# Second product with the adjacency: state blocks as weights, 512 adjacency columns streamed at once

**Profile.** How to read it: one execution, slowest core, us unless ns; L and a number is a source line. 1 busy time by engine, 2 the same in 40 slices (tenths; PEclk the granted TensorE clock), 3 DMA queues, 4 the chain that set the end, 5 groups by cost and what they waited for, 6 DMA issues and landing times. The chain is left out here.

```text
span 3000.6 us, 40413 instructions
## 1 busy us (share of the span) xinstructions
PE 1985.0 (66%) x12784; PEld 1557.7 (52%) x12784; DVE 2141.0 (71%) x6330; ACT 1423.5 (47%) x2383; POOL 1366.9 (46%) x850
## 2 busy tenths in 40 slices
PE   2878768888888768999999999540221253556400
PEld 2778726666667637888888887510221141214300
DVE  3898858888888638888888888638988355436642
ACT  1343338888888626766777666110110052313310
POOL 0000008866787605666666545762011137217275
PEclk9998979999999979999999999755665565555555
DMA  8999710000000012333232232520000023103111
GB/s 283 422 425 423 335 5 4 5 5 5 6 7 6 5 51 93 95 91 99 88 96 90 93 98 73 84 59 0 2 2 2 5 56 88 46 30 102 46 51 38
DMA packets 96321, 263.57 MB, mean 88 GB/s; under 512 B 22338, under 2 KB 57348, under 8 KB 83556
## 3 DMA queue, kind: packets, MB, share of 16 engines
q1 hardware_dynamic: 78692, 230.48, 22.1%
q0 software_dynamic: 17408, 30.46, 4.1%
HBM read 241.25 MB, written 19.63 MB: 87 GB/s over the span
## 5 line engine op out<-in xcount | busy, mean ns | idle before, releaser
L1811 POOL TENSOR_TENSOR l_prob<-l_prob,l_logit 128x1024 f32<-128x1024 f32 x256 | 602.1, 2362 | 569.6 <-ACT l_logit L1831 556.8
L1934 PE MATMUL l_acc_ps<-rows,l_turned 128*128 128x129 f32 x4096 | 572.1, 286 | 15.4 <-ACT l_turned L1840 14.6
L1934 PEld LDWEIGHTS l_acc_ps<-rows,l_turned 128*128 128x128 f32 x4096 | 516.0, 197 | 47.0 <-ACT l_turned L1840 40.9
L1840 ACT ACTIVATE l_turned<-l_turn_ps 128x512 f32<-128x512 f32 x512 | 305.6, 597 | 249.2 <-PE l_turn_ps L1923 248.1
L1987 DVE MAX8 l_cand<-l_logit 128x8 f32<-128x128 f32 x2048 | 402.3, 276 | 10.6 <-ACT l_logit L1823 4.8
L1923 PE MATMUL l_turn_ps<-unit_matrix,l_prob 128*128 128x128 f32 x2048 | 319.8, 286 | 82.7 <-POOL l_prob L1811 79.2
L170 PE MATMUL nb_r_ps<-rows,nb_adj_t 128*128 128x129 f32 x2048 | 257.1, 290 | 111.5 <-DMA nb_adj_t<-adj_tiles 111.5
L1923 PEld LDWEIGHTS l_turn_ps<-unit_matrix,l_prob 128*128 128x128 f32 x2048 | 241.8, 146 | 159.8 <-POOL l_prob L1811 113.9
L170 PEld LDWEIGHTS nb_r_ps<-rows,nb_adj_t 128*128 128x128 f32 x2048 | 252.0, 205 | 116.4 <-issue 56.8
L1850 ACT ACTIVATE l_prob<-l_logit,l_neg_top 128x1024 f32<-128x1024 f32 x256 | 292.0, 1144 | 5.5 <-DVE l_neg_top L1995 5.1
L1910 PE MATMUL l_logit_ps<-k_t,q_t 64*128 64x512 f32 x1024 | 276.6, 639 | 10.7 <-ACT l_logit L1823 7.7
(11 more groups left out here) (370 smaller groups left out, 3358.5 us busy)
## 6 DMA issues: line engine op xcount, KB each, us to landing
adj_rows<-adj SPq DMA_DIRECT2D x32, 2048.0 KB, 19.0
nb_adj_t<-adj_tiles SPq DMA_DIRECT2D x64, 1024.0 KB, 14.7
l_adj_t<-adj_tiles SPq DMA_DIRECT2D x128, 512.0 KB, 3.9
xa_dram<-l_out_tile SPq DMA_DIRECT2D x64, 64.0 KB, 3.7
kv_dram<-kv SPq DMA_DIRECT2D x8, 512.0 KB, 2.9
hp_dram<-fl_hp SPq DMA_DIRECT2D x8, 272.0 KB, 2.4
hp<-hp_dram SPq DMA_DIRECT2D x1, 2176.0 KB, 10.4
zx_dram<-rows SPq DMA_DIRECT2D x1, 2048.0 KB, 8.6
```

The lines of the kernel that those rows point to most:

```text
L1811: nc.gpsimd.tensor_tensor(p[:, wide(c)], p[:, wide(c)], mask[:, wide(c)], ALU.mult).then_inc(kept_ready, 1)
L1840: nc.scalar.activation(turned[g % 2][:, :], turn_ps[g % 2][:, :], ACT.Relu, scale=-1.0 if g // 2 < signs else 1.0).then_inc(turn_copied, 1)
L1934: last = nc.tensor.matmul(acc_ps[:, :], turned[g % 2][:, a * P:(a + 1) * P], rows[:, 4 * g + a, :], start=(g == 0 and a == 0), stop=(g == ...
```

**Old kernel.**

| what | value |
|---|---|
| time, median of 3 runs | 2999.96 us (2997.0 to 3003.51) |
| profiled execution: its own time, its span | 3002.69 us, 3000.6 us |
| busy: PE, PEld, DVE | 1985.0, 1557.7, 2141.0 us |
| busy: ACT, POOL | 1423.5, 1366.9 us |
| second R product, PE (L1946) | 258.9 us in 2048 instructions |
| its adjacency loads | 128 of 512 KB, 3.9 us from issue to landing |

**Reference program.**

```python
def _top_p_attention(X, W1, W2, W3):
    q = X @ W1.T @ W2.T;  k = X @ W3.T
    probs = softmax(q @ k.T / TAU)            # (4096, 4096)
    ...                                       # keep the largest probabilities up to mass 0.9
    A = probs * mask
    return A / jnp.maximum(A.sum(-1, keepdims=True), 1e-12)

# layer 0: X is (4096, 128), S = adj is (4096, 4096)
R = S + jnp.eye(N)
R = R / R.sum(-1, keepdims=True)
Z = jnp.zeros_like(X);  Xf = X;  Xa = X
for n in range(2):
    A = _top_p_attention(Xa, W1, W2, W3)
    Xf = R @ Xf                               # the R products
    Xa = A @ Xa
    Z = Z + Xf @ U1[n].T + Xa @ U2[n].T
h = X + Z
...                                           # layer norm of h; then three sparse graph layers over adj
```

**Change tried.** The adjacency is also handed over in a second layout, `adj_wide`, in which the 512 rows of four row tiles lie side by side. Each 128x128 block of `xf` is now the weight, and 512 adjacency columns are streamed through it; 32 such matmuls fill one group of four row tiles, and four more with the unit matrix add the state's own rows (R has the unit matrix in it). A load still holds 512 KB and still comes four times per row tile, now with two wide blocks in it. The result stands turned, features on partitions, and ScalarE copies it once in four tiles as 128x512. In the next phase the second product goes into its U1 product without a turn, the sum and the division over the whole array go, and the reciprocal degree is applied where the result is added to `z`.

```diff
--- before.py
+++ after.py
@@ -414,7 +414,7 @@
     V.drain()
 
 
-def beside_places(nc, adj, columns, rank_dram, perm, first_v, values, ranks, ident, xf1, xf2, rdeg, u1_t, z, zx_dram):
+def beside_places(nc, adj, columns, rank_dram, perm, first_v, values, ranks, ident, xf1, xf2_t, rdeg, u1_t, z, zx_dram):
 
 
 
@@ -434,9 +434,8 @@
         out_ps = [ps(f"out_ps{j}", [P, 4, D]) for j in range(2)]
         rows_gathered, numbered, more_listed, remapped = (
             new_sem(nm) for nm in ("mo_rows_gathered", "mo_numbered", "mo_more_listed", "mo_remapped"))
-        divided, turn_done, turned_sb, multiplied, z_added, z_stored = (
-            new_sem(nm) for nm in ("mo_divided", "mo_turn_done", "mo_turned_sb", "mo_multiplied", "mo_z_added",
-                                   "mo_z_stored"))
+        turn_done, turned_sb, multiplied, z_added, z_stored = (
+            new_sem(nm) for nm in ("mo_turn_done", "mo_turned_sb", "mo_multiplied", "mo_z_added", "mo_z_stored"))
 
         def sync(sp):
             sp.dma_start(number[:, :], columns.partition_broadcast(P)).then_inc(numbered, 16)
@@ -461,28 +460,26 @@
             def turn(g):
                 if g >= 2:
                     pe.wait_ge(turned_sb, g - 1)
-                if g == GROUPS:
-                    pe.wait_ge(divided, 1)
                 for a in range(4):
-                    t = 4 * (g % GROUPS) + a
-                    src = xf1[:, t, 0:D] if g < GROUPS else xf2[:, t, :]
-                    last = nc.tensor.transpose(turn_ps[g % 2][:, a * P:(a + 1) * P], src, ident[:, :])
+                    last = nc.tensor.transpose(turn_ps[g % 2][:, a * P:(a + 1) * P], xf1[:, 4 * g + a, 0:D], ident[:, :])
                 last.then_inc(turn_done, 1)
 
             turn(0)
             for g in range(2 * GROUPS):
-                if g + 1 < 2 * GROUPS:
+                if g + 1 < GROUPS:
                     turn(g + 1)
-                pe.wait_ge(turned_sb, g + 1)
+                if g < GROUPS:
+                    pe.wait_ge(turned_sb, g + 1)
                 if g >= 2:
                     pe.wait_ge(z_added, g - 1)
                 for a in range(4):
-                    last = nc.tensor.matmul(out_ps[g % 2][:, a, :], turned[g % 2][:, a * P:(a + 1) * P],
-                                            u1_t[g // GROUPS], start=True, stop=True)
+                    blk = slice((4 * (g % GROUPS) + a) * P, (4 * (g % GROUPS) + a + 1) * P)
+                    left = turned[g % 2][:, a * P:(a + 1) * P] if g < GROUPS else xf2_t[:, blk]
+                    last = nc.tensor.matmul(out_ps[g % 2][:, a, :], left, u1_t[g // GROUPS], start=True, stop=True)
                 last.then_inc(multiplied, 1)
 
         def scalar(act):
-            for g in range(2 * GROUPS):
+            for g in range(GROUPS):
                 act.wait_ge(turn_done, g + 1)
                 if g >= 2:
                     act.wait_ge(multiplied, g - 1)
@@ -490,17 +487,21 @@
 
         def vector(dve):
             V = nc.vector
-            V.tensor_tensor(xf2[:, :, :], xf2[:, :, :], xf1[:, :, 0:D], ALU.add)
             V.tensor_copy(own_f[:, :], perm[:, 0:1])
-            V.drain()
-            V.tensor_tensor(xf2[:, :, :], xf2[:, :, :], rdeg[:, :].unsqueeze(2).to_broadcast([P, T, D]), ALU.mult
-                            ).then_inc(divided, 1)
             for g in range(2 * GROUPS):
                 if g == GROUPS:
                     V.drain()
-                part = z[:, 4 * (g % GROUPS):4 * (g % GROUPS) + 4, :]
+                first = 4 * (g % GROUPS)
                 dve.wait_ge(multiplied, g + 1)
-                V.tensor_tensor(part, part, out_ps[g % 2][:, :, :], ALU.add).then_inc(z_added, 1)
+                if g < GROUPS:
+                    V.tensor_tensor(z[:, first:first + 4, :], z[:, first:first + 4, :], out_ps[g % 2][:, :, :], ALU.add
+                                    ).then_inc(z_added, 1)
+                else:
+                    for a in range(4):
+                        t = first + a
+                        last = V.scalar_tensor_tensor(out=z[:, t, :], in0=out_ps[g % 2][:, a, :],
+                                                      scalar=rdeg[:, t:t + 1], in1=z[:, t, :], op0=ALU.mult, op1=ALU.add)
+                    last.then_inc(z_added, 1)
             dve.wait_ge(numbered, 16)
             dve.wait_ge(rows_gathered, 16)
             clear_diagonal(V, adj_rows, number, own_f, diag_only)
@@ -1757,11 +1758,12 @@
         sign_ready = sem("sign_ready")
         side_sync, side_gpsimd, side_tensor, side_vector = side(sem, sb, ps)
         if beside is not None:
-            adj_tiles, xf, product = beside
+            adj_wide, xf, product_t = beside
             ADJ = 3
-            QUARTER = T // 4
-            adj_t = [sb(f"adj_t{h}", [P, QUARTER, P]) for h in range(ADJ)]
-            r_ps = ps("r_ps", [P, D])
+            PIECES = 4 * 4
+            BLOCKS = T // PIECES
+            adj_t = [sb(f"adj_t{h}", [P, BLOCKS, CHUNK]) for h in range(ADJ)]
+            r_ps = ps("r_ps", [D, CHUNK])
             adj_loaded = [sem(f"adj_loaded{h}") for h in range(ADJ)]
             adj_used, r_taken = sem("adj_used"), sem("r_taken")
         block = ctx.enter_context(nc.Block())
@@ -1774,8 +1776,9 @@
             def load_adj(n):
                 if n >= ADJ:
                     sp.wait_ge(adj_used, n - ADJ + 1)
+                piece = n % PIECES
                 sp.dma_start(adj_t[n % ADJ][:, :, :],
-                             adj_tiles[n // 4, :, (n % 4) * QUARTER:(n % 4 + 1) * QUARTER, :]
+                             adj_wide[n // PIECES, :, piece * BLOCKS:(piece + 1) * BLOCKS, :]
                              ).then_inc(adj_loaded[n % ADJ], 16)
 
             def store(t):
@@ -1865,10 +1868,10 @@
                 nc.scalar.copy(raw[t % 2][:, :], acc_ps[:, :]).then_inc(raw_ready, 1)
 
             def take_r(t):
-                if beside is None or t >= T:
+                if beside is None or t >= T or t % 4 != 3:
                     return
                 act.wait_ge(adj_used, 4 * (t + 1))
-                nc.scalar.copy(product[:, t, :], r_ps[:, :]).then_inc(r_taken, 1)
+                nc.scalar.copy(product_t[:, (t // 4) * CHUNK:(t // 4 + 1) * CHUNK], r_ps[:, :]).then_inc(r_taken, 1)
 
             for c in range(PARTS):
                 take(0, c)
@@ -1939,12 +1942,17 @@
                 if beside is None or t >= T:
                     return
                 n = 4 * t + quarter
-                if quarter == 0 and t >= 1:
-                    pe.wait_ge(r_taken, t)
+                group, piece = n // PIECES, n % PIECES
+                if piece == 0 and group >= 1:
+                    pe.wait_ge(r_taken, group)
                 pe.wait_ge(adj_loaded[n % ADJ], 16 * (n // ADJ) + 16)
-                for b in range(QUARTER):
-                    last = nc.tensor.matmul(r_ps[:, :], adj_t[n % ADJ][:, b, :], xf[:, quarter * QUARTER + b, 0:D],
-                                            start=(quarter == 0 and b == 0), stop=(quarter == 3 and b == QUARTER - 1))
+                for b in range(BLOCKS):
+                    last = nc.tensor.matmul(r_ps[:, :], xf[:, piece * BLOCKS + b, 0:D], adj_t[n % ADJ][:, b, :],
+                                            start=(piece == 0 and b == 0), stop=False)
+                if piece == PIECES - 1:
+                    for a in range(4):
+                        last = nc.tensor.matmul(r_ps[:, a * P:(a + 1) * P], xf[:, 4 * group + a, 0:D], ident[:, :],
+                                                start=False, stop=(a == 3))
                 last.then_inc(adj_used, 1)
 
             for c in range(PARTS):
@@ -2064,7 +2072,7 @@
             V.drain()
             V.tensor_tensor(unresolved[:, :], unresolved[:, :], ties[:, :], ALU.max)
             if beside is not None:
-                dve.wait_ge(r_taken, T)
+                dve.wait_ge(r_taken, T // 4)
             V.drain()
 
 
@@ -2686,18 +2694,18 @@
                     full_rows(nc, f"f{s}", BISECTIONS[s], (w_t[:, 2, :], w_t[0:DA, 3, :]), ident, k_t[0:DA, :], rows,
                               table, order[s], count_i, xa_dram[s], side)
 
-                with nc.sbuf_tensor("xf2", [P, T, D], F32) as xf2:
+                with nc.sbuf_tensor("xf2_t", [D, N], F32) as xf2_t:
                     with nc.sbuf_tensor("turned_lists", [P, T, ROW_LIST], I32) as turned_lists:
                         attention(0, None, plan_beside(nc, ident, rank_i, node_i, degree_order, row_lists, perm,
                                                        turned_lists, ids, values, first_v, rdeg_turned, own_values,
                                                        rest_i))
                     rows_again(0, a["x"], None, None)
                     copy_dram(nc, "xa0", [(rows[:, :, 0:D], node_view(xa_dram[0]))])
-                    attention(1, (a["adj_tiles"], xf1, xf2), ranks_beside(nc, rank_dram, ids, ranks))
```

(4 more changed lines are left out.)

**Outcome.** New time over old: 0.9968, so close to no change.

| | before | after |
|---|---|---|
| time, median | 2998.83 us (9 runs, 2996.42 to 3003.51) | 2988.01 us (9 runs, 2984.22 to 2993.16) |
| ratio to before, 95% interval | | 0.9968 (0.9959 to 0.9977) |
| profiled span | 3000.6 us | 2986.1 us |
| PE busy over the span | 1985.0 us | 1970.9 us |

The kernel is faster by 10.8 us, about half of the 22 us that were forecast. The page of the changed kernel: the R product (L1950, with the unit-matrix matmuls at L1954 beside it) and its loads.

The account below looks back on a forecast made before the run. TensorE's matmuls were taken to bound the second attention phase, VectorE close behind, and GpSimd's issue to end the next phase. 2999.96 - 16 (attention) - 6 (next phase) gave about 2978 us, range 2964 to 2991.

Parts of the forecast that it names:

- the 22 us that were forecast: Whole kernel: gain of 16 us in the second attention phase plus 6 us in the next phase.
- TensorE bounds the second attention phase: Second attention phase: TensorE's matmuls bound the tile, busy 98.5 of 100 us, with VectorE close behind at 86.
- A piece of the product takes 2.05 us narrow and 1.8 us wide, so TensorE saves 0.75 us per tile: R product, second attention phase: 8.2 us per tile narrow, 7.2 wide plus 0.25 unit-matrix share; saves 24 us in 32 tiles.
- The unit-matrix matmuls cost 0.25 us per tile: Second attention phase: the added unit-matrix matmuls take back 0.25 us of TensorE per row tile.
- VectorE's loop limits what can be kept to about 0.5 us per tile, 16 us: Second attention phase: VectorE gives back only the avoidable part of its 0.97 us wait for ScalarE's exponentials, 16 us in all.
- The next phase wins 6 us, because scatters stall under the two whole-array operations: Phase after attention: without two VectorE operations, GpSimd's scatters no longer take 3.76 and 4.23 us instead of 0.97; about 6 us.
- The additions that read PSUM left the scatters at 0.97 us: Phase after attention: small additions applying the degree read PSUM, so scatters beside them stay at 0.97 us.
- The way to the other side, a lower granted clock under wide matmuls: Second attention phase: clock 0.95 instead of 1.00 loses about 38 us, 3016 us; chance of slower by over 0.2% 0.04.

**Why the prediction missed by half.**

The kernel got faster by 10.8 us (ratio 0.9968, 0.9959 to 0.9977). The main cause is not the wide product. It is that two whole-array VectorE operations (the sum of the product and the state, then the product with the reciprocal degrees) left the phase after attention: with both put back the kernel took 2994.8 us instead of 2988.0, and the stretch from the end of attention through that phase 103.6 us instead of 96.7, against 103.9 before the change. The second attention phase, where the product was turned round, went from 764.1 to 763.3 us.

The terms below are per row tile; the phase has 32 tiles, each with four pieces of the product, and the unit matrix's matmuls come once in four tiles.

- **TensorE bounds the second attention phase.** Right. It is busy 98.5 of 100 us before and after, and with the unit-matrix matmuls left out, 64 instructions and 7.1 us of TensorE, the phase fell by 5.7 us.
- **A piece of the product takes 2.05 us narrow and 1.8 us wide, so TensorE saves 0.75 us per tile.** This is the step that failed, above all by its narrow term, 8.2 us for four pieces. The 2.05 us is the length of a row that runs to the end of the last matmul, and that end overlaps the next group; from start to next start the piece with this row takes 1.89 us, and others take 1.79, 0.112 us for each of 16 instructions. The wide piece takes 1.82 and 1.72 us, 0.43 for each of 4. So the forecast set a length with the overlap in it, counted once per piece, against a nearly correct pace. Columns streamed are the same in both forms, and the four times as many weight loads of the narrow form cost next to nothing, as the two paces show. The gain is 0.07 us per piece, 0.28 per tile; with the wide streams cut back into narrow ones, all else kept, the phase was longer by 6.5 us, 0.20 us per tile. The Trainium skill, "TensorE: Matmul & The Clock Gate", section "Back-to-back issue gap", gives an isolated matmul's gap at full clock as N/2.4 + 2.5 ns, by which an estimate is 55.8 ns at 128 columns and 215.8 at 512. The instructions of this trace take about twice that in both forms, 112 and 430 ns, so the trace agrees in the proportion and not in the size. The same section has 81 and 131 ns for streams in which each matmul has its own weight load, by which an estimate has four narrow ones at 2.5 times one wide one; in these float32 streams it was 1.04 times, and the measurement decides.
- **The unit-matrix matmuls cost 0.25 us per tile.** Right in size (0.89 us per group of four tiles, 0.22 per tile), and decisive once the gain was that small. The attention phase adds up from two separate runs: 764.1 before, plus 5.7 for the unit matrix (the phase without it), minus 6.5 for the width (the phase with narrow streams), is 763.3.
- **VectorE's loop limits what can be kept to about 0.5 us per tile, 16 us.** About right as a limit, not reached. With half of the product left out, 3.4 us of TensorE per tile, the phase fell by only 13.8 us, 0.43 us per tile, and VectorE's wait for ScalarE's exponentials of the short list from 0.99 to 0.51 us per tile. That VectorE's loop is what bounds there is read from its waits; no run shortened that loop. Of the 16 us booked to this phase 0.8 came, 15.2 too few; the total missed by only 11.2, because the next phase gave 1.2 more than forecast and 2.8 came that no step had forecast.
- **The next phase wins 6 us, because scatters stall under the two whole-array operations.** Right, 7.2 us. The two stalled scatters (3.76 and 4.23 us, now 1.01 and 0.99) account for 6.0; a third, under a later operation, is 0.6 shorter (4.45 against 5.08), and GpSimd's wait for the last scatter to land is 0.4 shorter (7.94 against 8.37), for which no run shows a cause. It is the kind of operation and not VectorE's length: with two MAX8 of 4.4 us in their place scatters stayed at about 1 us and the stretch at 97.4 us; and beside a VectorE operation that reads and writes 128x4096 once (MATCH_REPLACE8, 4.41 us) they took 0.96. The additions that read PSUM left the scatters at 0.97 us, as forecast. The Trainium skill, "GPSIMD Engine Reference", "Specifications", says that GpSimd shares its SBUF interfaces with VectorE, with contention when a VectorE instruction is in a 2-port perf mode or has two SBUF inputs; both operations have two, MAX8 has one, and the trace agrees (3.76 and 4.23 us against 1.01 and 0.99).
- **The way to the other side, a lower granted clock under wide matmuls, did not happen.** The granted clock is 1.00 in every 100 us of the attention phase after the change, and was 0.99 to 1.00 before.

The two stretches explain 8.0 us of the 10.8; the remaining 2.8 are about as large as the interval of the ratio (2.7 us to either side) and lie in code that did not change. They may still belong to the change: in all six kernels with the new layout the time fell, against the kernel before on the same chip, by 0.7 to 4.0 us more than these two stretches account for. One place shows in the traces: from the last flag of the first attention phase to the first negated top of the second, the kernel before took 75.5 us and those six 73.5 to 73.8. There is one trace of the kernel before, and no run tested this, so the cause stays open.

**What to carry to other kernels.**

Take the pace of pipelined matmuls from the start of one group to the start of the next, never from the length of a merged row, and set pace against pace. Here, on a TensorE that was already full at full clock with its weight loads hidden, streaming 512 columns per weight block instead of 128 was worth 3 to 4% of the product (0.07 of 1.79 to 1.89 us), so a few added matmuls ate it. Long two-input VectorE operations on SBUF beside a queue of GpSimd's indirect DMAs made that queue longer, by 2.8 to 4.2 us for each operation of 4.4. Move such operations away from the queue, or take one input from PSUM: as additions of 128x512 or 128x128 that read PSUM, the same work left the scatters at 0.97 us. No run had a single long operation with an input in PSUM.

**What the runs showed that was not expected.**

Narrow float32 matmuls with a weight load of 128 columns each ran at 0.112 us per instruction, against 0.43 us for four times the columns: the reload was all but free. And not all that TensorE was spared or given reached the phase, though it was busy 98.5 of 100 us: 9.0 us of width were worth 6.5, and 7.1 us of unit-matrix matmuls cost 5.7. What kept the rest was not tested.
